# Long TensorE pieces split in halves, one quarter less of the second batch's convolution folded on TensorE, and new ranks

**Profile.** The page is one execution under the profiler, slowest core; times in us unless marked ns, Lnnn a source line. Parts: engine busy times, 40 slices in busy tenths (PEclk is TensorE's granted clock), DMA queues, the critical chain, the costliest instruction groups (busy, mean ns, idle before and its releaser), DMA issues.

```text
span 909.5 us, 15531 instructions
## 1 busy us (share of the span) xinstructions
PE 802.0 (88%) x4742; PEld 616.1 (68%) x4742; DVE 557.6 (61%) x1938; ACT 559.4 (62%) x1299; POOL 506.8 (56%) x634
## 2 busy tenths in 40 slices
PE   7999999997999989988879996888989998859991
PEld 7769679766678757665666875475777875538870
DVE  5566779785668763737879673864676466723112
ACT  3898688776788756757657652565447673413550
POOL 4328338456546564568763367466665657463551
PEclk9999999899999999999989997899989999778996
DMA  9920000002010012311210011312232211125224
GB/s 295 404 105 2 1 1 1 1 27 57 18 30 13 31 35 56 100 33 38 67 55 13 24 39 48 106 51 62 68 103 58 57 41 43 55 61 176 80 62 150
DMA packets 52993, 60.70 MB, mean 67 GB/s; under 512 B 7099, under 2 KB 45243, under 8 KB 52699
## 3 DMA queue, kind: packets, MB, share of 16 engines
q1 hardware_dynamic: 43091, 39.36, 14.2%
q0 software_dynamic: 9536, 19.68, 6.4%
q10 hardware_dynamic: 288, 0.67, 0.3%
HBM read 26.61 MB, written 33.07 MB: 66 GB/s over the span
## 4 chain that ended last, share of the span: by engine, by line
PE 44%; DVE 17%; issue 11%; ACT 10%; POOL 9%; another core or an unknown queue 4%; DMA 4%; SPq 0%; DVEq 0%; POOLq 0%; ACTq 0%
PE psum L829 8%; PE psum L558 7%; PE psum L849 7%; POOL sorted_x L1800 4%; PE psum L638 3%; PE psum L778 2%; PE psum L763 2%; PE psum L768 2%; PE psum L553 2%; PE psum L871 2%; POOL sent_y L1810 1%; ACT f_xn L1451 1%; PE psum L628 1%; PE psum L597 1%
## 5 line engine op out<-in xcount | busy, mean ns | idle before, releaser
L1810 POOL DMA_INDIRECT sent_y<-e_y,e_sx x170 | 169.0, 994 | 156.1 <-ACT e_y L1638 119.5
L1800 POOL DMA_INDIRECT sorted_x<-g_xn,r_slot x128 | 126.2, 986 | 40.0 <-issue 34.9
L829 PE MATMUL psum<-gu_w,e_sx 128*128 x340 | 119.0, 477 | 4.6 <-ACT e_y L1638 2.4
L849 PE MATMUL psum<-d_w,e_h 88*128 x680 | 95.9, 287 | 13.8 <-ACT e_h L1456 7.6
L849 PEld LDWEIGHTS psum<-d_w,e_h 88*128 88x128 f32 x680 | 87.5, 199 | 26.3 <-issue 24.6
L1333 DVE TENSOR_TENSOR e_h<-e_h,psum 128x352 f32<-128x352 f32 x88 | 43.7, 504 | 98.7 <-ACT e_h L1630 84.4
L1456 ACT ACTIVATE e_h<-psum 88x512 f32<-88x512 f32 x88 | 49.7, 575 | 70.9 <-PE psum L558 33.4
L1638 ACT ACTIVATE e_y<-psum,e_sx 128x128 f32<-128x128 f32 x170 | 52.8, 365 | 52.3 <-PE psum L849 43.0
L829 PEld LDWEIGHTS psum<-gu_w,e_sx 128*128 128x128 f32 x340 | 61.0, 197 | 31.5 <-issue 12.9
L1630 ACT ACTIVATE e_h<-psum 128x352 f32<-128x352 f32 x88 | 39.1, 454 | 45.5 <-PE psum L829 28.3
L553 PE MATMUL psum<-ones 128*128 128x128 f32 x400 | 61.0, 294 | 3.1 <-POOL ones L1834 2.7
(11 more groups left out here) (262 smaller groups left out, 1940.6 us busy)
## 6 DMA issues: line engine op xcount, KB each, us to landing
e_sx<-sorted_x SPq DMA_DIRECT2D x82, 130.0 KB
sorted_x<-c_ys SPq DMA_DIRECT2D x8, 975.0 KB, 20.3
c_ys<-sent_y SPq DMA_DIRECT2D x14, 512.0 KB
sent_y<-e_y,e_sx POOLq DMA_INDIRECT x170
sorted_x<-c_ys SPq DMA_DIRECT2D x4, 520.0 KB, 16.9
xs<-in_x SPq DMA_DIRECT2D x8, 256.0 KB, 7.6
sorted_x<-g_xn,r_slot POOLq DMA_INDIRECT x128
out<-xs SPq DMA_DIRECT2D x7, 256.0 KB
```

The source lines that it names most:

```text
L829: last = e.matmul(two.banks[j].tile[:, 0:2 * IEXP], e_xT[k % SXS][:, j, :], gu_w[:, bass.ds(which[j] * (2 * IEXP), 2 * IEXP)], start=True, ...
L849: last = e.matmul(bank.tile[:, j * P:(j + 1) * P], e_hT[s][0:IHALF, (2 * j + c) * P:(2 * j + c + 1) * P], d_w[:, bass.ds(which[j] * (2 * D ...
L1800: e.indirect_dma_start(out=sorted_x[CHAIN_OF[g]], out_offset=bass.IndirectOffsetOnAxis(ap=r_slot[n][:, k, t:t + 1], axis=0), in_=rows[:, j ...
L1810: e.indirect_dma_start(out=sent_y[CHAIN_OF[g]], out_offset=bass.IndirectOffsetOnAxis(ap=e_sx[k % SXS][:, j, DM:DM + 1].bitcast(U32), axis= ...
```

**Old kernel.**

| | before |
|---|---|
| median of 3 runs, us | 911.36 |
| profiled execution, us | 910.77 |
| its span, us | 909.5 |
| granted TensorE clock, mean | 0.944 |
| PE busy, us (share) | 802.0 (88%) |
| DVE busy, us | 557.6 (61%) |
| ACT busy, us | 559.4 (62%) |
| POOL busy, us | 506.8 (56%) |

**Reference program.**

```python
x = x + 0.5 * _L0_ffn_ref(_layernorm(x), ...)     # dense weight + 8 LoRA experts of rank 16, softmax gate
x = x + _L0_attn_ref(x, ...)                      # Mamba2 on a layernorm
x = x + 0.5 * _L0_ffn_ref(_layernorm(x), ...)
x = x + 0.5 * _L1_ffn_ref(_layernorm(x), ...)     # 8 experts, top 2, and a shared expert of width 352
x = x + _L1_attn_ref(_layernorm(x), ...)          # linear attention, 16 heads of 8
x = x + 0.5 * _L1_ffn_ref(_layernorm(x), ...)

# in the Mamba2 part, 512 channels (4 quarters of 128), 4 taps:
xBC = conv_general_dilated(xBC, conv_w[:, None, :], padding=[(3, 0)], feature_group_count=512)
xBC = silu(xBC + conv_b)
x, Bm, Cm = split(xBC)         # quarters 0 and 1: x; quarter 2: B; quarter 3: C
h = h * decay + dt * x * B     # scan over the tokens
y = C @ h + D * x
```

**Patch.** Four stages of TensorE of long duration are cut in two by a second `yield`, so that another stage may be emitted between the halves, and so are the two matmuls of a `gates` chunk and the first stage of `chunk`. In the second batch only quarter 3 is folded; quarter 2 goes the way of quarters 0 and 1. `CHAINS` stays as it was. All ranks have new values, and with them the order of instructions on each engine.

```diff
-FOLDED = [(2, 3), (2, 3)]
+FOLDED = [(2, 3), (3,)]
...
-MAMBA = [149.71, 166.0, 162.92, -1104.29, -1420.2, 291.04, 1160.46, 2581.84]
+MAMBA = [-138.58, -25.43, 55.16, 84.79, -952.72, 365.69, 147.04, 802.65]
...
-SECOND = [1954.28, 2006.36, 2247.28, -850.71, 130444.12, 95415.47, 131563.19, 1209.55]
+SECOND = [1662.94, 1945.92, -1869856118.5, -138165.38, 11821612.5, 31535722.94, 50372040.21, 1209.55]
...
                 for n, (k, c) in enumerate(folded(b)):
-                    yield T + FOLD_AT + 3.6 * n, 3.43, ("bank", 1), ("w_fold", len(SCALED)), ("m_fold", k), ("m_cvf", k - 1)
+                    yield T + FOLD_AT + 3.6 * n, 1.72, ("bank", 1), ("w_fold", len(SCALED)), ("m_fold", k), ("m_cvf", k - 1)
                     bank = banks.take(("m_fold", k))
                     on.wait_ge(*bank.freed)
                     keep_busy(bank)
+                    bank.freed = ("m_cvf", k + 1)
                     on.wait_ge("w_fold", len(SCALED))
                     for tap in range(DCONV):
+                        if tap == DCONV // 2:
+                            yield T + FOLD_AT + 3.6 * n + 1.7, 1.72
                         last = e.matmul(bank.tile[:, :], fold_w[c][:, tap, :], m_xh[s][:, tap:tap + BT],
                                         start=(tap == 0), stop=(tap == DCONV - 1))
                     last.then_inc(*S.up("m_fold"))
-                    bank.freed = ("m_cvf", k + 1)
...
-                yield (t, 0.98, ("bank", 3), ("m_gated", k + 1 - CHUNKS), ("m_cv", TAPPED_BY[b + 1]), ("m_cvf", FOLDED_BY[b + 1]),
-                       ("m_run", b + 1))
+                yield t, 0.55, ("bank", 2), ("m_gated", k + 1 - CHUNKS), ("m_cv", TAPPED_BY[b + 1]), ("m_cvf", FOLDED_BY[b + 1])
...
                 bank.freed = ("m_gm", k + 1)
+                yield t + 0.5, 0.43, ("bank", 1), ("m_run", b + 1), ("m_decay", k)
                 bank = banks.take(("m_D", k))
...
                 for c in range(SCH):
-                    yield T + 7.0 + 2.0 * c, 1.71, ("bank", 2), ("s_up", SCH * i + c), ("g_any", i + 1)
+                    yield T + 7.0 + 2.0 * c, 0.86, ("bank", 1), ("s_up", SCH * i + c), ("g_any", i + 1)
...
                     bank.freed = ("s_silu", SCH * i + c + 1)
+                    yield T + 8.0 + 2.0 * c, 0.86, ("bank", 1)
                     bank = banks.take(("s_up", SCH * i + c))
...
-                yield T + 15.5, 2.67, ("bank", 1), ("s_h", SCH * i + SCH)
+                yield T + 15.5, 1.34, ("bank", 1), ("s_h", SCH * i + SCH)
...
                 for j in T4:
+                    if j == 2:
+                        yield T + 17.0, 1.34
```

More of the change, by code:

```diff
@@ L98 @@
 ATANH = [2.0 / (2 * k + 1) for k in range(8)]
-FIRST = [-3175.23, -3072.3, 127.27, 133.91, -591.21, -1103.73, 275.17, 372.29]
-AGAIN = [-419.7, -1152.66, -47.11, -1205.07, -201.29, -924.1, 994.85, 1610.79]
-MAMBA = [149.71, 166.0, 162.92, -1104.29, -1420.2, 291.04, 1160.46, 2581.84]
-CHUNK_AT = [444.47, 377.87, 81.69, -2478.13, 835.62, 994.98, 288.82, 168.4, 414.73, 427.39, -517.13, -416.56, 65.82, -580.42, -130.22, -763.14, -32.12, 254.66, -85.11, -60.62, -1194.9, -170.56, 274.33, -161.08, -6357.9, 1036.78, -6021.91, -4454.44, -4218.62, 923.8, 937.67, 963.18]
+FIRST = [-3612.89, -125.13, -103.45, -50.85, 72.4, -952.59, 253.56, 375.99]
@@ L106 @@
+AGAIN = [83.52, 27.43, -939.81, 333.8, 66.19, 755.92, 1550.44, 1608.73]
+MAMBA = [-138.58, -25.43, 55.16, 84.79, -952.72, 365.69, 147.04, 802.65]
+CHUNK_AT = [-115.74, -63.84, -67.65, -285.71, 543.25, 570.83, 1001.72, -49.0, 122.46, 124.66, -768.78, 131.17, -949.47, -1024.28, 270.56, -694.89, 313.73, -1683.33, -1326.75, 319.1, -30.46, 155.75, -104.74, 127.21, 750.87, -1569.24, -1543.65, -1415.24, 835.74, 1899.21, 1511.87, 1945.93]
 TAP_STEP = -2.4
 FOLD_AT = 35.0
-FINISH = [320.53, -4.23, 77.06, -1378.59, -1396.22, 425.97, 1227.98, 1698.07]
@@ L109 @@
[L109 to L113, removed]
@@ L114 @@
-SENDS = [-125.84, -774.66, -948.18, -22785.91, 64913.1, 1636.9, 83900.27, 800802.31]
-COMBINED = [2663.33, 1162.41, -841.72, 1133.57, -2422.44, 540.58, 19021.49, 18833.54, 1241314.16, 1242794.09, 20691.99, 9236.07, 2255.33, -5153.74, -6027.74, -6164.95]
-KV = [1081.64, 1205.91, 1600.14, 1632.04, -162.5, -9759.01, 4955.19, 5079.39]
-SECOND = [1954.28, 2006.36, 2247.28, -850.71, 130444.12, 95415.47, 131563.19, 1209.55]
+FINISH = [1024.03, 89.41, -1016.24, -1649.5, 207.08, -1323.65, -4949.64, 2432.69]
@@ new lines @@
+GATED = [-1025.7, -706.17, 252.04, 87.2, 465.61, 931.88, 3025.22, -129484.26, -155419371.7, -1870179405.94, -1848710311.62, -1712322496.65, 54679013.55, 50376320.75, 54664810.06, 54638041.35]
+SORTED = [-935.21, 382.79, 604.68, 3029.84, -50680.36, -1729437158.86, 4402634.75, 2352814.71]
+SCATTERS = [-867.2, 457.49, -94.4, -137741.33, -56823287.38, -52420041.57, 30891131.69, 38584464.36]
+PAIRED = [526.82, -8537.17, 1549.7, -1870164424.34, -1547284039.36, 8746694.15, 2670694.42, -20176321.28]
+PACE = [24.95, 1001.55, 54.49, 6.99, 8064371.5, 3805553.66, -7775.68, 6362497.62]
@@ new lines @@
+SENDS = [-1538.37, -3065.12, 1557.1, -52420132.98, -121993218.66, -18318035.9, 13928698.75, -6350244.83]
+COMBINED = [-3255.47, 252.35, 1412.72, 1594.88, -1851768961.69, -1852822066.52, 19211.04, 18940.31, -2045298.96, -111908.65, -2230705.47, -30111823.41, 2435.04, -4928.05, -6899.82, -6781.77]
+KV = [1979.63, 1611.13, 1677.32, 1636.46, -57317296.2, -694331416.59, -121751840.13, 11709206.76]
+SECOND = [1662.94, 1945.92, -1869856118.5, -138165.38, 11821612.5, 31535722.94, 50372040.21, 1209.55]
@@ L589, in ffn0 @@
                 bank.freed = ("f0_tT", i + 1)
-                yield T + 11.5, 1.78, ("bank", 1), ("f0_tT", i + 1)
+                yield T + 11.5, 0.89, ("bank", 1), ("f0_tT", i + 1)
                 bank = banks.take(("f0_out", i))
@@ L593, in ffn0 @@
                 keep_busy(bank)
+                bank.freed = ("f0_res", i + 1)
                 on.wait_ge("f0_tT", i + 1)
                 for j in T4:
+                    if j == 2:
+                        yield T + 12.4, 0.89
                     o = bank.tile[:, j * P:(j + 1) * P]
@@ L599, in ffn0 @@
                 last.then_inc(*S.up("f0_out"))
-                bank.freed = ("f0_res", i + 1)
                 yield None
@@ L722, in finish @@
                     bank.freed = ("m_gT", 2 * b + c + 1)
-                yield T + 3.0, 1.78, ("bank", 1), ("m_gT", 2 * b + 2)
+                yield T + 3.0, 0.89, ("bank", 1), ("m_gT", 2 * b + 2)
                 bank = banks.take(("m_out", b))
@@ L726, in finish @@
                 keep_busy(bank)
+                bank.freed = ("m_res", b + 1)
                 on.wait_ge("m_gT", 2 * b + 2)
                 for j in T4:
+                    if j == 2:
+                        yield T + 4.0, 0.89
                     for c in range(DINNER // P):
@@ L732, in finish @@
                 last.then_inc(*S.up("m_out"))
-                bank.freed = ("m_res", b + 1)
                 yield None
@@ L774, in gates @@
                 keep_busy(bank)
+                bank.freed = ("s_res", i + 1)
                 on.wait_ge("s_h", SCH * i + SCH)
                 for j in T4:
+                    if j == 2:
+                        yield T + 17.0, 1.34
                     for c in range(SCH):
@@ L780, in gates @@
                 last.then_inc(*S.up("s_down"))
-                bank.freed = ("s_res", i + 1)
                 yield None
```

**Estimate beforehand.** The prediction took TensorE as the fullest engine and largest part of the chain, with the rest of the span as gaps. It summed 911.4 - 4.7 (less folding) - 3 (gaps closed) to about 903.5 us, between 890 and 917 us.

**Outcome.** Run time went up by 3.5%.

| | before | after |
|---|---|---|
| median, us (ten runs each) | 914.6 (905.83 to 920.64) | 945.23 (938.81 to 951.12) |
| ratio to before, 95% interval | | 1.0348 [1.0307, 1.0389] |
| profiled execution, us | 910.77 | 950.49 |
| its span, us | 909.5 | 949.2 |
| granted TensorE clock, mean | 0.944 | 0.921 |

What follows compares the result with a forecast made beforehand.

Steps and rivals of the forecast that it cites:

- TensorE bounds the kernel, 88% of the span and 44% of the chain.: Whole kernel: TensorE is the fullest engine, 88% of the span, 44% of the chain; about 741 us real work, 168 us gaps.
- One quarter less in the fold takes 10.8 us from TensorE, worth 4.7 us.: TensorE, second batch: projections of 0.90 us replace folded pieces of 3.59 us; four blocks save 10.8 us, worth 4.7 us.
- VectorE gains 9.0 us, and can take them early in the stretch.: VectorE, near 300 to 450 us: 4 x 3 added passes of 0.75 us, absorbed early, lengthening the path into chunks late.
- Halves and new ranks close 3 us of the gaps.: TensorE's gaps: short urgent stages get in sooner, closing 2 to 4% of 168 us, 3 to 7 us; 3 counted.
- The strongest way to slower: an order laid out for a rough clock meets the chip, 919 us.: Second batch's chunks: unfilled waits on expert rows and VectorE, 8 us or so, give 919 us; slower by over 0.3%: 0.20.

**Why the prediction was wrong.**

**The main cause.** The kernel became slower because in the new order more of TensorE's work that other engines wait for falls under trains of indirect DMAs. While GpSimd issues them back to back, one every 1.3 us or so, the signals of matmuls (the raising of the semaphore that a consumer waits for) come long after the recorded end of the matmul and hold the consumer. The number that shows it: with each of the 298 indirect DMAs replaced by an operation of GpSimd (0.88 us each for 0.99), the old order took 820.07 us and the new one 827.71 us, 7.6 us apart; with the DMAs in place they took 914.6 and 945.23 us, 30.6 us apart. So 23 us of the loss are a higher price of the same DMAs. That this price is paid through late signals is read from the traces: waits of VectorE and ScalarE whose releaser the profile cannot name went from 100.3 to 168.4 us in sum, and the share of the chain that it gives to "another core or an unknown queue" from 34 to 64 us of the span. Without the DMAs both are gone. With the DMAs spread out by an extra operation on GpSimd behind 128 of them, the same waits fell to 12.2 us, though the kernel took 982.25 us, as GpSimd came to 30% of the chain. Late signals of over 5 us went from two or three to seven or eight, by how the incomplete records are paired. The trains themselves grew: six of twelve or more DMAs where there were three.

**"TensorE bounds the kernel, 88% of the span and 44% of the chain."** Right as a reading, and incomplete. The prediction took the other 168 us of the span as gaps of the order, which more freedom could close, and the busy time as work. Without indirect DMAs the same old order left TensorE idle 33.0 us where it had 84.1, and the same matmuls were 770.4 us busy in place of 802.0, most of that by the clock. About 95 us of the old kernel were the price of its indirect DMAs, GpSimd's own time for them included. The 4% of the chain for "an unknown queue" stood on the page of before, and the prediction did not ask what it was.

**"One quarter less in the fold takes 10.8 us from TensorE, worth 4.7 us."** The size was off and the worth had the wrong sign. The matmuls over shifted inputs fell from 57.4 to 46.0 us (-11.4) and not by a quarter, 14.4 us: the twelve pieces that stay, now cut in halves, took 3.83 us each in place of 3.59. The projections, four more of them, rose from 16.3 to 23.6 us (+7.3), against the 3.6 us that was estimated. That leaves 4.1 us saved. With the DMAs replaced the projections took 20.7 us with and 16.3 us without the change, and the shifted matmuls 45.9 us, so 7.1 us would have been saved; the lower clock ate part of it (the longest projection took 1.22 us, the usual one 0.59). And in the new order with the quarter folded again, the kernel took 939.52 us: the move out of the fold cost 5.7 us.

**"VectorE gains 9.0 us, and can take them early in the stretch."** Too small. The passes over the convolution's quarters went from 36.9 to 54.8 us, 17.9 us more, and their mean from 771 to 913 ns. Two passes of 4.95 and 4.74 us make 8.2 us of this, over the usual 0.75. Neither lies in a train: beside the first, from 211.03 to 215.98 us, GpSimd ran seven operations on 128x256 values back to back (211.40 to 215.42 us), and beside the second, from 333.6 us, seven more (333.74 to 337.76 us). With the DMAs replaced the passes took 47.7 us, with a longest of 1.25 us, and with the quarter folded again in the new order 40.7 us. The longer passes may be the reason for the 5.7 us, since VectorE's work in the second batch lengthens the way into the chunks; no run took the passes apart from the fold.

**"Halves and new ranks close 3 us of the gaps."** This is the step that failed. It took the gaps for the order's own, and part of them were waits for signals that were late by up to 14.0 us; the new order met more of these. The idle time of TensorE between its recorded matmuls rose from 84.1 to 112.2 us, the matmuls on ones from 61.0 to 64.1 us, and the time at half the clock from 103.8 to 152.2 us. Even with no indirect DMA in the way, the new order is 7.6 us slower and not faster, with TensorE idle 39.2 us in place of 33.0.

**"The strongest way to slower: an order laid out for a rough clock meets the chip, 919 us."** The direction was right. The wait was the wrong one and the size too small. It named waits for the experts' rows and for VectorE, worth 8 us; measured were late signals of TensorE itself. In one case the shared expert's down projection is recorded as ended at 191.99 us, fourteen indirect DMAs follow each other from 182.0 to 200.67 us, and VectorE gets the signal at 200.87 us. The code's planner charges at most 1.6 us for this, so by its own clock an order that runs into a train costs next to nothing.

This case differs from a sentence of the Trainium skill. "SBUF — State Buffer", section "Who interferes with whom", says that a DMA never contends with a compute engine, and leaves only the port that VectorE and GpSimd share. Here TensorE's signals were up to 14.0 us late beside trains of indirect DMAs and never over 0.02 us late without them; the measurement decides, though it does not show that the memory's ports are where TensorE is held. That TensorE's records hide it agrees with "Perfetto Trace Analysis", section "Summary: the profiler window per engine type", by which TensorE's reported end is an estimate and its actual end is hidden: here the end is recorded at 191.99 us and the signal at 200.87 us.

**What stays open.** Which part of the chip holds TensorE was not found: the DMAs were replaced with all that belongs to them, GpSimd's work of issuing them and the packets. It is not the bytes: with 16 rows in place of 128 for each DMA the packets stayed at 9,536, and the old order took 932.47 us, longer than with full rows. Whether longer trains or other work under them did more was not separated, and the 7.6 us that stay without the DMAs have no shown cause. Nor was one single stage moved out from under a train, so it is not shown which of the new ranks did the harm, and the halves were not tried alone. That the eight long waits are the ones that cost is read from the trace; the runs show the sum.

**What to carry to other kernels.**

When the chain has a share for "another core or an unknown queue" on a kernel that runs on one core, compare the time of the signal with the recorded end of the instruction that gives it, and look at what GpSimd issues in between: a matmul that others wait for should not end in a train of indirect DMAs. A planner or an estimate that orders work around such trains must charge them by measurement, here a mean of 1.2 to 2.7 us for each signal with four DMAs begun in the 5 us ahead, and up to 14 us at worst. And before gaps (168 us here) are put down to the order, one run with the suspect DMAs replaced in place tells how much of them an order can reach.

**What the runs showed of the hardware.**

- **Trains of indirect DMAs hold up TensorE.** None or one begun in the 5 us before a matmul's end: its signal came 0.01 us after the recorded end. Two: 0.02 to 0.24 us in the mean, over both orders and both ways of pairing the incomplete records. Three: 0.48 to 0.72. Four: 1.20 to 2.72, and over 0.6 us late in more than half of the cases. With the DMAs replaced, not one signal was over 0.02 us late.
- **Fewer rows did not help.** A DMA of 16 rows took 0.88 us of GpSimd and one of 128 rows 0.99 us, with 32 packets each, and the unnamed share of the chain grew (4% to 9% in the old order).
- **A pass of VectorE stretched beside GpSimd's own operations.** A pass of 128x512 values with both inputs in the on-chip memory, usually 0.75 us, took 4.95 us beside seven back-to-back GpSimd operations of 0.60 us each (211.40 to 215.42 us in the new kernel), with no indirect DMA in that stretch. Plain DMAs ran there too, and no run took the two apart.
- **The clock falls as well.** In the case of the down projection above the granted clock was 0.5 of full speed, 1.2 GHz, from 197.75 to 207.99 us, after TensorE had stood without recorded work since 193.89 us; so the lower clock also covered the first matmuls after the wait. View of the windows of the kernel after (stretch, length, busy PE, PEld, DVE, ACT, POOL, clock, DMA, GB/s), around this wait and the longest one:

```profile
190.00:201.00 11.00, 3.46 (x30) 3.06 (x29) 0.40 (x2) 3.11 (x7) 8.42 (x13) 0.85 0.14 48
...
796.00:811.00 15.00, 5.10 (x19) 2.59 (x18) 1.75 (x7) 0.48 (x1) 9.52 (x14) 0.58 0.15 47
```

  The compute engines other than GpSimd are mostly idle there (5.10 us of the 15.00 busy on TensorE, 1.75 on VectorE, 0.48 on ScalarE in the second window), and the DMA engines are at 14 to 15%: the transfers themselves are far from filling them. Over the whole new kernel the clock stood at half for 152.2 us, 95.0 us of it with matmuls recorded, which so took up to 47.5 us longer; with the DMAs replaced it was 39.8 us, 22.3 us of it with matmuls.
